# The output projection of a gated cross-attention kernel as three f32r products in place of one f32 product

**Profiler page.** The page is one execution under the profiler, slowest core; times in us unless marked ns, Lnnn a source line. Parts: engine busy times, 40 slices in busy tenths (PEclk is TensorE's granted clock), DMA queues, the critical chain, the costliest instruction groups (busy, mean ns, idle before and its releaser), DMA issues.

```text
span 1384.5 us, 64530 instructions
## 1 busy us (share of the span) xinstructions
PE 1333.1 (96%) x26416; PEld 1207.4 (87%) x26416; DVE 1140.3 (82%) x2373; ACT 969.2 (70%) x1071; POOL 454.1 (33%) x568
## 2 busy tenths in 40 slices
PE   6999999999999999999999999999999999998596
PEld 5899988998988889898899999999999999997496
DVE  6678888888888888888888888888888888886574
ACT  6577777777777777777777777777777777775364
POOL 5423223334343322333333332222233333211255
PEclk9999999999999999999999999999999999999699
DMA  6343221222222222122222222212222222210141
GB/s 192 110 139 103 71 77 43 76 77 69 79 68 77 79 69 71 47 76 79 69 79 67 79 79 69 74 44 78 77 69 79 74 71 79 69 52 6 49 118 61
DMA packets 72610, 105.47 MB, mean 76 GB/s; under 512 B 7462, under 2 KB 52881, under 8 KB 72562
## 3 DMA queue, kind: packets, MB, share of 16 engines
q1 hardware_dynamic: 68834, 98.19, 23.5%
q0 software_dynamic: 3584, 6.62, 1.5%
q10 hardware_dynamic: 144, 0.00, 0.0%
HBM read 64.10 MB, written 41.60 MB: 76 GB/s over the span
## 4 chain that ended last, share of the span: by engine, by line
PE 84%; DVE 6%; ACT 3%; issue 3%; POOL 3%; DMA 1%; POOLq 0%; ACTq 0%; SPq 0%; DVEq 0%
PE ps L1312 41%; PE ps L1381 21%; PE ps L1402 18%; ACT ex L1214 2%; PE ps L1428 2%; POOL out L696 2%; DVE at_p L778 1%; DVE ex L825 1%; DVE kt_p L786 1%; PE ps L1417 1%; DVE cb L831 1%; DVE kt_p L784 1%; PE ps L1411 1%; POOL dest L690 0%; ACT hs L1146 0%
## 5 line engine op out<-in xcount | busy, mean ns | idle before, releaser
L1214 ACT ACTIVATE ex<-ps,m_bias,m_scale 120x1600 f32<-120x1600 f32 (+1 forms) x384 | 648.0, 1688 | 169.3 <-PE ps L1381 164.3
L825 DVE TENSOR_SCALAR ex<-ex 120x1600 f32<-120x1600 f32 (+1 forms) x384 | 388.9, 1013 | 114.7 <-ACT ex L1214 114.7
L1381 PE MATMUL ps<-qbd,kt_p 32*120 32x200 f32 (+1 forms) x9216 | 339.7, 277 | 1.9 <-ACT ex L1214 1.2
L1381 PEld LDWEIGHTS ps<-qbd,kt_p 32*120 32x120 f32 (+1 forms) x9216 | 273.4, 179 | 71.9 <-ACT ex L1214 30.4
L1312 PE MATMUL ps<-wv_p,at_p 128*120 128x256 f32 (+1 forms) x2304 | 322.1, 289 | 1.8 <-DVE kt_p L786 0.3
L1312 PE MATMUL ps<-at_p,wk_p 128*128 128x362 f32 x1536 | 302.9, 340 | 0.0
L1312 PEld LDWEIGHTS ps<-wv_p,at_p 128*120 128x120 f32 (+1 forms) x2304 | 283.9, 182 | 19.7 <-DVE kt_p L786 6.9
L649 POOL DMA_INDIRECT rec_d<-rec,slot_u x32 | 55.4, 1730 | 630.5 <-DVE slot_u L957 317.2
L1312 PEld LDWEIGHTS ps<-at_p,wk_p 128*128 128x128 f32 x1536 | 249.6, 189 | 13.1
L1402 PE MATMUL ps<-ex,v_pair 120*17 120x100 f32 x8192 | 199.7, 249 | 0.0
L1402 PEld LDWEIGHTS ps<-ex,v_pair 120*17 120x17 f32 x8192 | 180.0, 98 | 0.6 <-issue 0.4
(11 more groups left out here) (169 smaller groups left out, 1244.0 us busy)
## 6 DMA issues: line engine op xcount, KB each, us to landing
at_raw<-ctx_t SPq DMA_DIRECT2D x128, 361.0 KB, 3.0
rec_d<-zeros SPq DMA_DIRECT2D x32, 1040.0 KB, 5.7
recs<-rec_d SPq DMA_DIRECT2D x32, 130.0 KB, 2.1
x_all<-x SPq DMA_DIRECT2D x5, 640.0 KB, 7.3
x_in<-x SPq DMA_DIRECT2D x32, 100.0 KB
w_gu<-w_ffn SPq DMA_DIRECT2D x8, 352.0 KB, 3.6
rec_d<-rec,slot_u POOLq DMA_INDIRECT x32, 3.5
out<-y_out,dest POOLq DMA_INDIRECT x32, 2.5
```

The lines of the kernel that those rows point to most:

```text
L825: dve.tensor_scalar(e, e, EXP_LO, EXP_HI, ALU.max, ALU.min).then_inc(clipped, 1)
L1214: ac.activation(ex[0:n, u % NE], sps[0:n], ACT.Exp, bias=column(m_bias, n, t, g), scale=column(m_scale, n, t, g)).then_inc(exped, 1)
L1381: last = pe.matmul(sps[0:n, i, m * HR * S:(m + 1) * HR * S], kt_p[rows, x_, c % 2, m, o:o + n], qbd[rows, y, m].rearrange("p h s -> p (h s ...
```

**Timings so far.**

| what | value |
|---|---|
| time, median of 3 runs (lowest to highest) | 1385.83 us (1385.07 to 1385.92) |
| the profiled execution: its own time, and its span | 1386.27 us, 1384.5 us |
| granted TensorE clock, mean over the span | 0.985 |
| busy: TensorE (matmuls), VectorE, ScalarE, GpSimd | 96%, 82%, 70%, 33% |
| chain that ended last: TensorE, of it L1428 (the output projection) | 84%, 2% |
| ScalarE copy of 121x256 f32 (L1195), mean of one | 374 ns |
| GpSimd at 128x512 f32: cast (L553), subtraction (L558) | 618 ns, 1967 ns |

**Reference program.**

```python
ctx = jnp.einsum('bhst,bhtd->bhsd', probs, v)
ctx = ctx.transpose(0, 2, 1, 3).reshape(B, S, H)
delta = _nan_clean(ctx @ Wo.T + bo)          # the output projection: per batch 100x256 by 256x256
delta = rs * delta
...                                          # layer norm of delta, gate, residual
x = x + jnp.tanh(g_ffn[0]) * _L0_ffn_ref(_layernorm(x, axis=-1), ...)
```

**Patch.** The output projection becomes six f32r products: for each half of the channels part by part, part by rest, rest by part. ScalarE rounds the turned-back contexts (in unit 7), VectorE subtracts that part to get the rest (in unit 9, after `weigh` and before `keys_first`), and TensorE waits for the rest. GpSimd splits the weights once, in the first batches, after the bias has been projected. To make room, the two tiles dlt and zed move into the old weights, nt into a part of ct, passed into ct, and the constant ones into ones_r.

```diff
+        wo_p = sb(top, "wo_p", [P, 2, KC, D], F32R)
+        dlt, zed = wo_sb[:, 0], wo_sb[:, 1]
...
+        nt = ct[:, 0:KC]
+        nt_p = sb(top, "nt_p", [P, 2, KC, P], F32R)
...
             stage_q(2)
+            pool.wait_ge(bias_projected, 1)
+            nc.gpsimd.tensor_copy(wo_p[:, 0], wo_sb[:]).then_inc(wo_split, 1)
+            pool.wait_ge(wo_split, 1)
+            nc.gpsimd.tensor_tensor(wo_p[:, 1], wo_sb[:], wo_p[:, 0].bitcast(F32), ALU.subtract
+                                    ).then_inc(wo_split, 1)
...
+            def context_lo(p):
+                dve.wait_ge(nt_hi, p + 1)
+                dve.tensor_tensor(nt_p[:, 1], nt, nt_p[:, 0].bitcast(F32), ALU.subtract).then_inc(nt_lo, 1)
...
+                        if u == 9:
+                            context_lo(p)
...
             turn_back(p)
             centre_delta(q)
+            context_lo(p)
             first_residual(q)
...
+            def context_hi(p):
+                ac.wait_ge(ctx_back, p + 1)
+                used(ac, o_projected, p)
+                ac.copy(nt_p[:, 0], nt).then_inc(nt_hi, 1)
...
                     expo(b, u, g)
+                    if u == 7 and p is not None:
+                        context_hi(p)
...
+            context_hi(B - 1)
             norm_x1(B - 2)
...
             def project_ctx(p, dst):
-                pe.wait_ge(ctx_back, p + 1)
-                for m in range(KC):
-                    last = pe.matmul(dst, nt[:, m, 0:S], wo_sb[:, m], start=m == 0, stop=m == KC - 1)
-                last.then_inc(o_projected, 1)
+                pe.wait_ge(nt_lo, p + 1)
+                if isinstance(p, int) and p == 0:
+                    pe.wait_ge(wo_split, 2)
+                parts(dst, lambda a, m: nt_p[:, a, m, 0:S], lambda b, m: wo_p[:, b, m], KC).then_inc(o_projected, 1)
```

More of the change, by code:

```diff
@@ L125, in build @@
         tri_f = sb(top, "tri_f", [P, P])
-        ones = sb(top, "ones", [P, P])
         ones_r = sb(top, "ones_r", [P, P], F32R)
+        ones = ones_r[:].bitcast(F32)
         region_e = sb(top, "region_e", [P, E])
@@ L136, in build @@
         skip_e = sb(top, "skip_e", [1, E])
-        passed = sb(top, "passed", [1, 2, NJ, E - 1])
         tab_f = sb(top, "tab_f", [1, 2, NJ])
@@ L144, in build @@
         ct = sb(top, "ct", [P, G, P])
+        nt = ct[:, 0:KC]
+        passed = ct[0:1].rearrange("p g n -> p (g n)")[:, 0:2 * NJ * (E - 1)].rearrange("p (a n e) -> p a n e", a=2, n=NJ)
         cn = sb(top, "cn", [P, KC, P])
-        nt = sb(top, "nt", [P, KC, P])
+        nt_p = sb(top, "nt_p", [P, 2, KC, P], F32R)
         den = sb(top, "den", [P, 3, G, G])
-        dlt = sb(top, "dlt", [P, D])
-        zed = sb(top, "zed", [P, D])
         st_d = sb(top, "st_d", [P, 6])
@@ L296, in build @@
         ctx_back = sem("ctx_back")
+        nt_hi = sem("nt_hi")
+        nt_lo = sem("nt_lo")
+        wo_split = sem("wo_split")
         o_projected = sem("o_projected")
@@ L581, in route_constants @@
             def route_constants():
-                nc.gpsimd.memset(ones[:], 1.0).then_inc(route_consts, 1)
                 nc.gpsimd.memset(low[:], 1.0).then_inc(route_consts, 1)
@@ L591, in route_constants @@
                 nc.gpsimd.iota(number_i[:], [[1, NJ]], base=0, channel_multiplier=0).then_inc(route_consts, 1)
-                pool.wait_ge(route_consts, 8)
-                nc.gpsimd.affine_select(out=tri_f[:], in_=ones[:], compare_op=ALU.is_ge, fill=0.0, base=-1,
+                pool.wait_ge(route_consts, 7)
+                nc.gpsimd.affine_select(out=tri_f[:], in_=ones, compare_op=ALU.is_ge, fill=0.0, base=-1,
                                         pattern=[[1, P]], channel_multiplier=-1).then_inc(route_consts, 1)
@@ L596, in route_constants @@
                                         pattern=[[1, E], [-1, E]], channel_multiplier=0).then_inc(route_consts, 1)
-                pool.wait_ge(route_consts, 10)
+                pool.wait_ge(route_consts, 9)
                 for dst, src in ((tok_f[:], tok_i[:]), (tri[:], tri_f[:]), (region_e[:], small_i[:, 0]), (iota_e[:], small_i[:, 1]),
@@ L658, in _ @@
             clear_weights()
-            pool.wait_ge(route_consts, 16)
+            pool.wait_ge(route_consts, 15)
             stage_q(2)
+            pool.wait_ge(bias_projected, 1)
[3 more added lines that the diff above has]
+                                    ).then_inc(wo_split, 1)
             pool.wait_ge(gates_applied, 3)
@@ L863, in turn_back @@
                 used(dve, o_projected, p)
-                dve.transpose(nt[:].rearrange("p m n -> p (m n)"), cn[:].rearrange("p m n -> p (m n)")
+                dve.transpose(nt.rearrange("p m n -> p (m n)"), cn[:].rearrange("p m n -> p (m n)")
                               ).then_inc(ctx_back, 1)
+            def context_lo(p):
+                dve.wait_ge(nt_hi, p + 1)
+                dve.tensor_tensor(nt_p[:, 1], nt, nt_p[:, 0].bitcast(F32), ALU.subtract).then_inc(nt_lo, 1)
             def keep_delta(p):
@@ L1051, in _ @@
             dve.wait_ge(side_set, 3)
-            dve.wait_ge(route_consts, 16)
+            dve.wait_ge(route_consts, 15)
             with dve.Fori(2, B - 1) as b:
@@ L1237, in exp_gap, with attend @@
                 ac.activation(r_m[0:S, 4:5], r_m[0:S, 3:4], ACT.Exp).then_inc(gap_exped, 1)
-            def attend(b, q, last_batch):
+            def attend(b, p, q, last_batch):
                 for u in range(UPB):
@@ L1261, in _ @@
             split_hi(2, 0)
-            attend(0, None, False)
-            attend(1, None, False)
+            attend(0, None, None, False)
+            attend(1, 0, None, False)
             with ac.Fori(2, B - 1) as b:
-                attend(b, b - 2, False)
-            attend(B - 1, B - 3, True)
+                attend(b, b - 1, b - 2, False)
+            attend(B - 1, B - 2, B - 3, True)
+            context_hi(B - 1)
             norm_x1(B - 2)
@@ L1493, in _ @@
             pe.wait_ge(side_set, 3)
-            pe.wait_ge(route_consts, 16)
+            pe.wait_ge(route_consts, 15)
             with pe.Fori(2, B - 1) as b:
```

**Forecast.** The prediction took TensorE to bound the loop. About 2.9 us won over 32 batches and 0.3 us added behind the last batch sum to -2.6 us, giving 1383.1 us, between 1380.8 and 1385.6 us.

**Effect.** The kernel needs nearly the same time, 0.24% less.

The change takes 1382.60 us in the median of 20 runs (1381.22 to 1384.32), beside 1385.91 us for the kernel before in runs of the same chips. The ratio is 0.9976 with a 95% interval of 0.9970 to 0.9982, so the kernel is faster by 0.24%, or 3.3 us. The profiled execution took 1384.01 us, with a span of 1382.1 us. VectorE is busy for 1156.0 us in place of 1140.3 us, ScalarE for 979.3 us in place of 969.2 us, TensorE for 1328.4 us in place of 1333.1 us.

A forecast was written before the change was run, and what follows sets the result against it.

The forecast's parts named there:

- The price of a product: Output projection on TensorE: six f32r products at 0.128 us each take 0.77 us, gaining 0.09 us a batch, about 2.9 us.
- The slack on VectorE: Unit 9, before the next keys' rounding: the subtraction costs 0.35 to 0.4 us, keys still ready 0.3 us early for TensorE.
- The weight split on GpSimd: Splitting the output weights once on GpSimd, some 2.6 us, lies tens of microseconds ahead of its first use.
- The tail: Behind the last batch: rounding and subtraction add some 0.8 us, six products take some 0.5 us less; 0.3 us added.
- The strongest way to the other side: Unit 9's subtraction delays keys beyond 0.3 us slack; each batch loses 0.2 us, about 1390 us; slower by over 0.2%: 0.07.

**Why the prediction was right, and by which steps.**

The forecast was 1383.1 us, and the kernel took 1382.6 us. The main cause is the one that was named: six f32r products hold TensorE's chain 0.16 us a batch less than the four matmul records of the two f32 products, in a loop where TensorE is busy for 398.9 of 400 us. Each batch takes 3.02 us in place of 3.18 us for the output projection and the value projections around it. With the f32 products put back and everything else of the change kept, the kernel took 1387.0 us beside 1383.2 us for the change on the same chip: the gain was gone.

- **The price of a product was mis-sized.** The forecast divided 2.31 us for 18 products by 18 and took 0.128 us each, 0.77 us for six, and so a gain of 0.09 us a batch and 2.9 us in all. The chain shows 3.02 us for 24 products, so six more cost 0.71 us. The 2.31 us hold some 0.2 us that don't grow with the count; the row of before with six products behind the f32 ones already said 0.71 us. The gain was 0.16 us a batch, 4.9 us over the 31 projections of the loop.
- **The slack on VectorE was right.** VectorE's subtraction of the rounded contexts stands ahead of the next keys. It was put at 0.35 to 0.4 us with 0.3 us of slack left until TensorE wants these keys; it takes 0.42 us, moves what follows by less, and leaves 0.47 us. TensorE doesn't wait there.
- **The weight split on GpSimd was judged by the wrong thing.** The forecast dismissed it since its first use lies tens of microseconds later. It was not its use but what stood behind it on GpSimd that counted: a subtraction of expert weights came 2.7 us later, met VectorE's subtraction, made that 2.42 us long in place of 0.90 us, and TensorE waited 1.11 us. That is 1.2 us of the gain. With the split moved earlier the subtraction took 0.90 us again and this wait was gone; but then GpSimd's clearing of a tile ran into a VectorE clip at 51 us, which cost 0.8 us, and the kernel took 1382.4 us beside 1383.2 us, a difference that isn't clear of noise.
- **The tail**, the chain of steps behind the last batch, was put at 0.3 us more and cost 0.48 us.
- **The strongest way to the other side** (the subtraction holding back the keys, and each batch losing 0.2 us) didn't happen. But the loop did have a limit nearby, which the forecast had not seen: 0.28 us of idle VectorE ahead of a clip, 0.44 us before, in which GpSimd gets its step on the statistics of the last batch done. With two products in place of six that gap closed and the kernel took 1386.6 us, slower than with six; with GpSimd's addition of beta moved ahead of its scatter as well it took 1370.2 us.

Two sizes that were off, the loop's gain (4.9 us in place of 2.9 us) and the missed collision (1.2 us), partly cancelled. The sum came out nearer than its terms, and that is luck.

**What to carry to other kernels.**

Price an extra instruction by the difference between two groups of different length in the chain (24 products less 18), not by a group's time over its count. A piece of work that is off the path and early still shifts everything behind it on its engine: look at what it moves, and what that will run beside on an engine that it can hold up. When TensorE is made faster and nothing comes of it, look for a short idle gap that has closed elsewhere; here exchanging two GpSimd steps was worth 16 us to a kernel with two products and nothing to the one with six.

**What the runs showed of the hardware.**

- VectorE and GpSimd held each other up, both ways round. A VectorE subtraction of two SBUF tensors went from 0.90 to 2.42 us under a GpSimd subtraction and ended 0.78 us after it; a GpSimd instruction on 100x1 went from 0.68 to 2.23 us under VectorE.
- The kind of instruction made the difference. Under one GpSimd clearing of 3.52 us, which only writes, VectorE's subtraction of two SBUF tensors kept its 0.91 us, while its clip of one SBUF tensor went from 0.98 to 2.15 us. The Trainium skill gives this distinction in "SBUF — State Buffer", section "Who interferes with whom": two SBUF inputs contend with GpSimd's reads and not with its writes, while copies, casts and tensor_scalar in a two-port mode contend with either. These rows agree; that the clip ran in such a mode no row shows.
- How long a small GpSimd instruction waits on VectorE differed. With two products in place of six L629 (a tensor_scalar on 100x1) waited through a clip and a subtraction that follow each other without a gap, and ended with the second at 624.9 us. In the change L632 (a tensor_tensor on 100x1) started beside the same clip, took 1.41 us, and ended at 624.76 us, in the middle of the subtraction that runs until 625.14 us. So VectorE instructions without a gap between them don't always shut GpSimd out; what decides is open. L629 itself was done in 0.68 us where VectorE left a gap of 0.28 us.
- At a granted clock of 1.00 in this stretch (the 2.4 GHz level) six f32r products of 256 columns add 0.71 us to a group of the same kind, while two f32 products of the same columns, each recorded as two matmuls, hold the chain for 0.86 us.
